# One macaron block on eight cores: the step orders of all four engines rewritten

## The diff under test

The four lists of `ORDER` hold the same steps in another order. No instruction is added or taken away by hand; which PSUM bank a projection's product uses follows from TensorE's list, and the table loads of ScalarE follow from the order of its functions. The core of the diff:

```diff
     "tensor": parsed("""
-        wsum.0 wsum.1 keep.0 T.0.0 T.0.1 keep.1 keep.2 wsum.2 up.0.0 up.0.1 up.0.2 T.1.0 up.0.3 T.1.1 up.0.4
...
-        c.2.3 B.1.0 c.2.4 c.3.0 ds.1.0 decays.0 decays.1 c.3.1 c.3.2 c.3.3 decays.2 decays.3 decays.4 decays.5
-        c.3.4 decays.6 decays.7 decays.8 decays.9 decays.10 decays.11 decays.12 decays.13 seg.2.0 decays.14
-        decays.15 X.2.0 z.3.0 X.2.1 X.2.2 c.3.5 ct.2.0 decays.16 X.2.3 B.2.0 z.3.1 xt.0 decays.17 ds.2.0 bg.0
-        decays.18 decays.19 skipx.0 tds.0 xt.1 yst.0 yoff.0 z.3.2 xt.2 bg.1 diag.0 yst.1 yoff.1 tds.1 turn.0
...
+        keep.0 wsum.0 wsum.1 T.0.0 T.0.1 keep.1 keep.2 wsum.2 up.0.0 up.0.1 T.1.0 T.1.1 up.0.2 up.0.3 down.0.0
...
+        c.2.1 c.2.2 c.2.3 c.2.4 c.3.0 decays.0 decays.1 decays.2 decays.3 c.3.2 c.3.1 decays.4 decays.5 decays.6
+        decays.7 decays.8 decays.9 decays.10 decays.11 c.3.3 decays.12 decays.13 z.3.0 decays.14 decays.15 c.3.4
+        decays.16 decays.17 c.3.5 decays.18 decays.19 seg.2.0 ds.1.0 z.3.2 X.2.2 X.2.1 X.2.3 X.2.0 z.3.1 B.2.0
+        xt.0 xt.1 bg.0 ds.2.0 yoff.0 xt.2 yst.0 bg.1 tds.0 skipx.0 diag.0 yoff.1 yst.1 xt.3 turn.0 bg.2 tds.1
...
     "vector": parsed("""
-        stats.F.0 aggr.F.0 var.F.0 thr.0 quant.0 thr.1 quant.1 xlo.0.0 xlo.0.1 stats.F.1 aggr.F.1 var.F.1 thr.2
-        hid.0.0 hid.0.1 quant.2 stats.F.2 hid.0.2 hid.0.3 aggr.F.2 var.F.2 hid.0.4 hid.0.5 stats.F.3 aggr.F.3
...
-        conv.1.4.3 state.0 xnlo.3.0 xnlo.3.1 w.1 xwl.1.1 xwl.1.0 dts.3.0 dts.3.1 xwl.1.2 conv.2.0.0 xwl.1.3
-        conv.2.0.1 conv.2.1.0 conv.2.0.2 conv.2.1.1 conv.2.0.3 conv.2.1.2 dts.3.8 conv.2.1.3 dts.3.9 conv.2.3.0
-        dts.3.10 conv.2.2.0 dts.3.11 conv.2.2.1 dts.3.12 dts.3.13 conv.2.3.1 dts.3.14 conv.2.2.2 dts.3.15
-        dts.2.8 dts.3.16 dts.2.9 dts.3.17 conv.2.3.2 conv.2.2.3 conv.2.4.0 dts.2.10 conv.2.3.3 conv.3.0.0
...
-        conv.3.4.0 conv.3.0.3 conv.3.4.1 conv.3.3.1 conv.3.4.2 conv.3.3.2 conv.3.2.3 conv.3.3.3 conv.3.4.3 w.2
-        xwl.2.1 xwl.2.0 ct.2.0 xwl.2.2 conv.3.5.0 xwl.2.3 conv.3.5.1 conv.3.5.2 conv.3.5.3 xdt.0 state.2 g.0 m.0
-        xdt.1 t2.0 t1.0 g.1 s.0 xdt.2 y.0 gate.0 m.1 t2.1 t1.1 g.2 ms.0 s.1 y.1 gate.1 t2.2 m.2 t1.2 g.3 xdt.3
...
+        thr.0 stats.F.0 aggr.F.0 var.F.0 quant.0 thr.1 stats.F.1 aggr.F.1 xlo.0.0 var.F.1 quant.1 xlo.0.1 thr.2
+        quant.2 hid.0.0 hid.0.1 stats.F.2 aggr.F.2 var.F.2 hid.0.2 stats.F.3 aggr.F.3 hid.0.3 hid.0.4 var.F.3
...
+        xnlo.3.0 xnlo.3.1 conv.1.4.2 conv.1.4.3 state.0 dts.3.0 dts.3.1 ct.2.0 w.1 xwl.1.3 xwl.1.0 xwl.1.1
+        xwl.1.2 dts.3.8 dts.3.9 dts.3.10 conv.2.0.0 dts.3.11 conv.2.0.1 dts.3.12 dts.3.13 conv.2.1.0 dts.3.14
+        conv.2.0.2 dts.3.15 dts.2.8 dts.3.16 dts.2.9 dts.3.17 conv.2.1.1 conv.2.0.3 conv.2.1.2 conv.2.2.0
...
+        conv.3.1.2 conv.3.2.3 conv.3.3.0 conv.3.1.3 conv.3.4.0 conv.3.3.1 conv.3.4.1 conv.3.3.2 conv.3.5.0
+        conv.3.3.3 conv.3.5.1 conv.3.4.2 conv.3.5.2 conv.3.4.3 conv.3.5.3 state.1 w.2 xwl.2.2 xwl.2.1 xwl.2.3
+        xwl.2.0 xdt.0 g.0 xdt.1 state.2 t2.0 m.0 t1.0 xdt.2 g.1 s.0 y.0 gate.0 t2.1 m.1 g.2 t1.1 s.1 ms.0 xdt.3
...
     "scalar": parsed("""
-        abs.0 abs.1 apply.F.0 abs.2 xhi.0.0 xhi.0.1 sig.0.0 sig.0.1 apply.F.1 hhi.0.0 hhi.0.1 sig.0.2 xhi.1.0
...
-        B.1.0 dts.2.5 csig.2.0 dts.2.6 csig.2.1 dts.2.7 c.2.4 c.3.0 stack.0 csig.2.2 csig.2.3 decays.0 decays.1
-        decays.2 decays.3 c.3.1 c.3.2 decays.4 decays.5 c.3.3 decays.6 decays.7 decays.8 decays.9 c.3.4
-        decays.10 decays.11 decays.12 decays.13 seg.2.0 decays.14 decays.15 csig.2.4 z.3.0 csig.3.0 csig.3.1
-        c.3.5 csig.3.2 csig.3.3 B.2.0 z.3.1 csig.3.4 csig.3.5 decays.16 decays.17 w3last decays.18 btok.0
-        decays.19 xb.0 z.3.2 btok.1 xb.1 sqr.0 btok.2 z.3.3 gt.0 xb.2 sqr.1 gt.1 btok.3 xb.3 gt.2 apply.F.4
...
+        abs.0 abs.1 apply.F.0 xhi.0.0 xhi.0.1 abs.2 apply.F.1 sig.0.0 sig.0.1 hhi.0.0 hhi.0.1 xhi.1.0 sig.0.2
...
+        c.2.2 c.2.3 c.2.4 c.3.0 decays.0 decays.1 stack.0 decays.2 decays.3 c.3.1 decays.4 decays.5 decays.6
+        decays.7 decays.8 decays.9 c.3.2 decays.10 decays.11 decays.12 decays.13 c.3.3 decays.14 decays.15
+        decays.16 decays.17 c.3.4 c.3.5 decays.18 decays.19 seg.2.0 z.3.0 csig.2.0 csig.2.1 csig.2.2 csig.2.3
+        csig.2.4 z.3.2 csig.3.0 csig.3.1 csig.3.2 csig.3.3 csig.3.4 csig.3.5 B.2.0 z.3.1 btok.0 xb.0 btok.1 xb.1
+        sqr.0 gt.0 btok.2 xb.2 sqr.1 gt.1 xb.3 btok.3 z.3.3 apply.F.4 gt.2 xhi.4.0 xhi.4.1 sqr.2 sqr.3 gt.3
...
     "gpsimd": parsed("""
-        make.0 make.1 make.2 pow.F.0 pow.F.1 wimup hlo.0.0 hlo.0.1 xlo.1.0 hlo.0.2 xlo.1.1 hlo.0.3 pow.F.2 clear
-        hlo.0.4 wiscale hlo.0.5 pow.F.3 hlo.1.0 make.3 hlo.1.1 xlo.2.0 hlo.1.2 xlo.2.1 pow.M.0 hlo.1.3 hlo.1.4
-        hlo.1.5 xnlo.0.0 xnlo.0.1 hlo.2.0 dts.0.0 dts.0.1 xlo.3.0 hlo.2.1 hlo.2.2 xlo.3.1 hlo.2.3 make.4
-        silu.0.0 silu.0.1 hlo.2.4 pow.M.1 make.5 dts.0.14 hlo.2.5 silu.0.2 hlo.3.0 dts.0.17 silu.0.3 xnlo.1.0
-        xnlo.1.1 hlo.3.1 bmask.0 hlo.3.2 dts.1.0 hlo.3.3 dts.1.1 hlo.3.4 bmask.1 hlo.3.5 silu.0.4 silu.1.0
-        pow.M.2 silu.1.1 pow.M.3 silu.1.2 dts.1.14 xnlo.2.0 xnlo.2.1 dts.1.17 silu.1.3 bmask.2 bmask.3 dts.2.0
-        silu.1.4 dts.2.1 dts.2.14 decay.1 dts.2.17 decay.2 xw.0 xu.0 sd.0 xu.1 sum.0 xw.1 sd.1 xu.2 sum.1 xw.2
...
+        make.0 make.1 make.2 make.3 make.4 make.5 pow.F.0 pow.F.1 wimup hlo.0.0 hlo.0.1 pow.F.2 hlo.0.2 xlo.1.0
+        xlo.1.1 hlo.0.3 wiscale hlo.0.4 hlo.0.5 pow.F.3 xlo.2.0 hlo.1.0 hlo.1.1 pow.M.0 hlo.1.2 xlo.2.1 hlo.1.3
+        clear hlo.1.4 hlo.1.5 xnlo.0.0 xnlo.0.1 xlo.3.0 xlo.3.1 dts.0.0 dts.0.1 hlo.2.0 pow.M.1 hlo.2.1 hlo.2.2
+        hlo.2.3 silu.0.0 silu.0.1 hlo.2.4 hlo.2.5 silu.0.2 dts.0.14 hlo.3.0 dts.0.17 silu.0.3 hlo.3.1 silu.0.4
+        xnlo.1.0 xnlo.1.1 hlo.3.2 hlo.3.3 dts.1.0 dts.1.1 hlo.3.4 hlo.3.5 pow.M.2 bmask.0 bmask.1 pow.M.3
+        silu.1.0 dts.1.14 xnlo.2.0 silu.1.1 dts.1.17 xnlo.2.1 silu.1.2 silu.1.3 silu.1.4 decay.1 dts.2.0 dts.2.1
+        bmask.2 bmask.3 dts.2.14 dts.2.17 decay.2 xu.0 xw.0 xu.1 sd.0 sum.0 xw.1 xu.2 sd.1 sum.1 xw.2 rs.0 sd.2
+        sum.2 rs.1 xu.3 pow.F.4 sum.3 rs.2 rs.3 pow.F.5 hlo.4.0 hlo.4.1 pow.F.6 hlo.4.2 hlo.4.3 hlo.4.4 hlo.4.5
```

More of the change, by code:

```diff
@@ L94 @@
-        X.0.2 up.3.5 X.0.3 c.1.0 down.3.0 c.1.1 down.3.1 c.1.2 down.3.2 down.3.3 down.3.4 down.3.5 c.1.3 B.0.0
-        c.1.4 t.2.0 t.2.1 ds.0.0 t.3.0 t.3.1 seg.1.0 dt.2.0 X.1.0 dt.3.0 X.1.1 c.2.0 X.1.2 X.1.3 c.2.1 c.2.2
-        c.2.3 B.1.0 c.2.4 c.3.0 ds.1.0 decays.0 decays.1 c.3.1 c.3.2 c.3.3 decays.2 decays.3 decays.4 decays.5
-        c.3.4 decays.6 decays.7 decays.8 decays.9 decays.10 decays.11 decays.12 decays.13 seg.2.0 decays.14
-        decays.15 X.2.0 z.3.0 X.2.1 X.2.2 c.3.5 ct.2.0 decays.16 X.2.3 B.2.0 z.3.1 xt.0 decays.17 ds.2.0 bg.0
@@ new lines @@
+        up.0.4 up.0.5 down.0.1 down.0.2 wnorm.0.0 up.1.0 up.1.1 T.2.0 down.0.3 down.0.4 down.0.5 T.2.1 up.1.2
+        up.1.3 down.1.0 down.1.1 up.1.4 up.1.5 t.0.0 down.1.2 t.0.1 up.2.0 up.2.1 down.1.3 T.3.0 T.3.1 down.1.4
+        down.1.5 dt.0.0 c.0.0 c.0.1 up.2.2 up.2.3 down.2.0 c.0.2 down.2.1 up.2.4 up.2.5 c.0.3 c.0.4 up.3.0
+        down.2.2 up.3.1 up.3.2 t.1.0 down.2.3 down.2.4 t.1.1 down.2.5 seg.0.0 up.3.3 X.0.3 X.0.2 up.3.4 X.0.0
+        dt.1.0 up.3.5 X.0.1 c.1.0 c.1.1 down.3.0 down.3.1 down.3.2 down.3.3 down.3.4 down.3.5 B.0.0 c.1.2 t.2.0
@@ new lines @@
+        t.2.1 c.1.3 c.1.4 ds.0.0 t.3.0 t.3.1 dt.3.0 seg.1.0 ct.2.0 dt.2.0 X.1.3 X.1.0 X.1.2 B.1.0 X.1.1 c.2.0
+        c.2.1 c.2.2 c.2.3 c.2.4 c.3.0 decays.0 decays.1 decays.2 decays.3 c.3.2 c.3.1 decays.4 decays.5 decays.6
+        decays.7 decays.8 decays.9 decays.10 decays.11 c.3.3 decays.12 decays.13 z.3.0 decays.14 decays.15 c.3.4
+        decays.16 decays.17 c.3.5 decays.18 decays.19 seg.2.0 ds.1.0 z.3.2 X.2.2 X.2.1 X.2.3 X.2.0 z.3.1 B.2.0
+        xt.0 xt.1 bg.0 ds.2.0 yoff.0 xt.2 yst.0 bg.1 tds.0 skipx.0 diag.0 yoff.1 yst.1 xt.3 turn.0 bg.2 tds.1
@@ L104 @@
+        skipx.1 diag.1 yoff.2 out.0 yst.2 bg.3 turn.1 skipx.2 diag.2 out.1 tds.2 turn.2 z.3.3 skipx.3 yst.3
+        yoff.3 T.4.0 diag.3 T.4.1 out.2 turn.3 up.4.0 up.4.1 out.3 up.4.2 up.4.3 tt.0 up.4.4 up.4.5 tt.1
+        down.4.0 down.4.1 down.4.2 up.5.0 down.4.3 up.5.1 up.5.2 down.4.4 up.5.3 up.5.4 down.4.5 up.5.5 down.5.0
+        down.5.1 down.5.2 down.5.3 down.5.4 down.5.5
     """),
     "vector": parsed("""
-        stats.F.0 aggr.F.0 var.F.0 thr.0 quant.0 thr.1 quant.1 xlo.0.0 xlo.0.1 stats.F.1 aggr.F.1 var.F.1 thr.2
@@ L117 @@
-        conv.1.4.3 state.0 xnlo.3.0 xnlo.3.1 w.1 xwl.1.1 xwl.1.0 dts.3.0 dts.3.1 xwl.1.2 conv.2.0.0 xwl.1.3
-        conv.2.0.1 conv.2.1.0 conv.2.0.2 conv.2.1.1 conv.2.0.3 conv.2.1.2 dts.3.8 conv.2.1.3 dts.3.9 conv.2.3.0
-        dts.3.10 conv.2.2.0 dts.3.11 conv.2.2.1 dts.3.12 dts.3.13 conv.2.3.1 dts.3.14 conv.2.2.2 dts.3.15
-        dts.2.8 dts.3.16 dts.2.9 dts.3.17 conv.2.3.2 conv.2.2.3 conv.2.4.0 dts.2.10 conv.2.3.3 conv.3.0.0
-        dts.2.11 conv.2.4.1 dts.2.12 stack.1 conv.2.4.2 conv.2.4.3 dts.2.13 conv.3.0.1 conv.3.1.0 conv.3.0.2
@@ L122 @@
```

(25 more changed lines are left out.)

31 lines of the change are left out of this document (17 added, 14 removed).

## The program it belongs to

```python
x = x + 0.5 * ffn(layernorm(x))              # w1, w2: 256 -> 704, w3: 704 -> 256, all quantized to -1, 0, 1
x = x + mamba(layernorm(x))
x = x + 0.5 * ffn(layernorm(x))
def ffn(x):   return bitlinear(sigmoid(bitlinear(x, w1)) * bitlinear(x, w2), w3)
def quantize(w): return clip(round(w / (mean(abs(w)) + 1e-8)), -1, 1)
def mamba(h):
    z, xBC, dt = split(h @ W_in * mup)       # 512, 512 + 128 + 128, 64 heads
    xBC = silu(conv_b + sum(conv_w[:, k] * xp[:, k:k + L] for k in range(4)))
    dt = softplus(dt + dt_bias); dA = exp(-dt * exp(A_log))
    state = state * dA + (dt * x) outer B    # for each token
    y = state . C + D * x
    g = y * silu(z); return (g * rsqrt(mean(g * g) + 1e-5) * norm_w) @ W_out
# x is [2, 2048, 256], float32
```

## Where the time went without the edit

| what | us |
|---|---|
| time, median of 3 runs | 234.01 (233.56 to 234.36) |
| profiled execution: span of the slowest core | 231.8 |
| spans of the eight cores | 229.9 to 231.8 |
| TensorE busy | 196.0 (85%) |
| ScalarE busy | 177.9 (77%) |
| VectorE busy | 176.9 (76%) |
| GpSimd busy | 142.7 (62%) |

### One profiled run, no edit

How to read it: one execution, slowest core, us unless ns; L and a number is a source line. 1 busy time by engine, 2 the same in 40 slices (tenths; PEclk the granted TensorE clock), 3 DMA queues, 4 the chain that set the end, 5 groups by cost and what they waited for, 6 DMA issues and landing times.

```text
span 231.8 us, 6105 instructions; the slowest of 8 cores (229.9 to 231.8 us)
## 1 busy us (share of the span) xinstructions
PE 196.0 (85%) x1889; PEld 124.8 (54%) x1889; DVE 176.9 (76%) x417; ACT 177.9 (77%) x356; POOL 142.7 (62%) x167
## 2 busy tenths in 40 slices
...
GB/s 115 255 272 274 154 62 6 0 3 0 0 3 3 0 0 3 1 3 3 0 1 3 0 0 3 3 0 3 0 0 7 4 3 3 0 3 3 3 4 91
DMA packets 9456, 7.47 MB, mean 32 GB/s; under 512 B 4752, under 2 KB 8528, under 8 KB 9424
## 3 DMA queue, kind: packets, MB, share of 16 engines
...
...
## 4 chain that ended last, share of the span: by engine, by line
PE 60%; issue 11%; DVE 10%; POOL 6%; ACT 6%; DMA 5%; SPq 0%; DVEq 0%; ACTq 0%; POOLq 0%
PE bank L537 17%; PE bank L571 9%; DMA dec<-w2T_in 5%; PE bank L724 3%; PE bank L1182 3%; PE bank L1081 3%; PE bank L701 3%; PE bank L1219 2%; PE bank L715 2%; POOL shared L675 2%; PE bank L1159 2%; DVE xc_light L1006 2%; PE bank L1149 2%; PE bank L580 2%; PE bank L1196 2%
## 5 line engine op out<-in xcount | busy, mean ns | idle before, releaser
L537 PE MATMUL bank<-shared,w12T 128*128 128x512 f16 x176 | 41.4, 379 | 1.5 <-DVE shared L660 1.4
L1006 DVE SCALAR_TENSOR_TENSOR xc_light<-bank,cw,xc_light 128x509 f32<-128x509 f32 (+2 forms) x45 | 33.5, 745 | 0.5 <-issue 0.2
L675 POOL TENSOR_TENSOR shared<-shared 128x512 f16<-128x512 f32 (+1 forms) x24 | 28.6, 1195 | 4.4 <-ACT shared L669 4.3
L724 PE MATMUL bank<-xnT,wi 128*128 128x512 f16 x126 | 29.8, 379 | 1.7 <-DVE seam L979 1.6
L537 PEld LDWEIGHTS bank<-shared,w12T 128*128 128x128 f16 x176 | 16.8, 98 | 19.3 <-issue 2.4
L571 PE MATMUL bank<-w3T,shared 128*128 128x256 f16 (+1 forms) x192 | 24.0, 272 | 0.2 <-POOL shared L675 0.2
L660 DVE SCALAR_TENSOR_TENSOR shared<-bank,shared 128x512 f32<-128x512 f32 (+1 forms) x24 | 16.4, 684 | 7.9 <-ACT shared L651 5.6
L571 PEld LDWEIGHTS bank<-w3T,shared 128*128 128x128 f16 (+1 forms) x192 | 18.4, 97 | 6.4 <-issue 1.5
L1237 ACT ACTIVATE XB<-xdt 32x128 f32<-32x128 f32 x64 | 19.6, 307 | 2.3 <-PE bank L1182 1.6
L724 PEld LDWEIGHTS bank<-xnT,wi 128*128 128x128 f16 x126 | 11.9, 98 | 14.4 <-issue 3.1
L487 POOL TENSOR_TENSOR rstdF<-vepsF,mhalf 128x4 f32<-128x4 f32 (+2 forms) x7 | 6.2, 886 | 20.3 <-DVE vepsF L478 20.3
...
## 6 DMA issues: line engine op xcount, KB each, us to landing
...
```

What stands on the lines that cost most here:

```text
L537: ins = nc.tensor.matmul(dst[0:n, :], w12T[:, k, col:col + n], xsplit[f][j][:, k, 0:pass_tokens(f)], start=(k == 0 and j == 0), stop=(k == ...
L675: nc.gpsimd.tensor_tensor(low, src, high, ALU.subtract).then_inc(hlo_ready, 1)
L724: ins = nc.tensor.matmul(dst[:], wi16[jw][:, k, col:col + P], xnT[:, jx, k, :], start=(i == 0), stop=(i == len(PRODUCTS) - 1))
L1006: ins = nc.vector.scalar_tensor_tensor(out=dst[:, shift:], in0=src[:, 0:UNIT - shift], scalar=cw[:, n, tap:tap + 1], in1=dst[:, shift:], o ...
```

## A guess before measuring

The prediction took the kernel before the scan as bound by turns: VectorE with ScalarE close behind, earlier GpSimd, VectorE and TensorE together. 234.0 - 3.3 - 1.5 + 1.6 = 230.8 us, scan and second FFN at zero; range 226.8 to 235.2.

## On the chip

Run time went up by 5.5%.

| what | before | after |
|---|---|---|
| time, median | 233.78 us | 247.29 us |
| ratio of the times | | 1.0552, 95% interval 1.0491 to 1.0612 |
| profiled execution, span of the slowest core | 231.8 us (core 7) | 245.2 us (core 0) |
| spans of the eight cores | 229.9 to 231.8 us | 241.9 to 245.2 us |
| mean granted TensorE clock of a core | 0.996 to 1.000 | 0.948 to 0.979 |

The account below looks back on a forecast made before the run.

Parts of the forecast that it names:

- The decays start sooner and the first product with the mask no longer waits for them.: Before the scan: grouping all twenty decays before any Silu saves ScalarE 5.1 us of table loads; booked -3.3 us.
- I book only VectorE's idle time there: Around the decays: VectorE still has convolution work, so the gain is about 2.8 us idle, plus half a microsecond at scan's entry.
- The masks on GpSimd, -1.5 us.: First FFN: token masks move into GpSimd's idle head, two block masks behind low halves; half of TensorE's 3.1 us idle gained.
- The head, +1.6 us: Kernel's start: VectorE takes statistics (1.40 us) and third quantization (2.83 us) earlier, delaying first up products, partly caught up; +1.6 us.
- The way to slower that was named,: At the head, 1.40 + 2.83 us wholly lost; VectorE's convolutions hold later gain to 1.5 us: 236.7 us; slower 0.21.

## Looking back

### Why the prediction was wrong: the decays were not what the scan waited for

The forecast was 230.8 us, 3 us faster; measured was 247.3 us, 13.5 us slower. The main cause is the order between 138 and 169 us, which puts behind the last decay the work that the scan needs. With the new order in that stretch alone, and nearly all else old, the kernel took 243.97 us, 10.5 us over the kernel before; with the new order everywhere behind 107 us it took 244.52 us. One piece of it was isolated: the state product of unit 1 moved behind the decays costs 4.5 us by itself in the kernel before (238.12 us). The other 6 us of the stretch are read from the traces, not isolated.

That stretch is enough for most of the loss, but in the whole change it is not alone. On core 0 the decays already begin 9.6 us late, and the stretch adds 6.2 us up to the scan's first mask product. With the new order behind 107 us these two are 5.2 and 7.3 us, with the stretch alone 1.2 and 8.1 us. No run has the whole change with this stretch alone put back. Two kernels with this stretch old and one earlier stretch new began their decays 11.3 and 11.9 us late and their first mask product 15.8 and 10.7 us late, so the old order does not make a late start of the decays good.

*"The decays start sooner and the first product with the mask no longer waits for them."* This is the step that failed. Two of its facts came true. ScalarE lost four table loads of 1.28 us (356 instructions became 352), and the twenty decays take 20.4 us from first to last product where they took 29.7 us on the same core. But they started 9.6 us late, waiting for the decay rates from a VectorE that was busy 24.7 of the 25.5 us ahead of them. And what the old order did ahead of them and between them had to be done somewhere: five Silus of unit 2, six of the own unit, a gate's product, unit 2's transposes and the state products of units 1 and 2. The new order put it behind the last decay, in series, and with it a second gate's product of 1.46 us that used to follow the own unit's first transposes. On core 0 these transposes come 9.1 us after the last decay product's end, where they came 5.6 us ahead of its start, and the first product with the mask 17.2 us after that start, where it was 1.8 us. A row that shows an engine going back and forth between two tables shows a cost, 5.1 us here, but not that the cost lies on the path; the question to ask was what the alternation bought. It bought an early start for everything that the scan needs beside the decays.

*"I book only VectorE's idle time there."* Its idle time, about 2.8 us, was taken as what could be gained. VectorE got more of it in one place and more work time in another. With the stretch from 138 to 169 us alone exchanged, it was busy only 5.7 of the 12 us from 150 to 162 us, against 11.5 before, since the projection products that feed its last convolution stood behind blocks of decays. In the whole change it was instead full up to 167 us. Some of its steps ran longer: the softplus step of 128x256 elements took 765 ns on the mean where it took 417 ns, 5.6 us in sixteen of them, 3.2 us of that from 82 to 89 us and 2.4 us between 114 and 143 us.

*The masks on GpSimd, -1.5 us.* They moved as said, the 2 us piece to 8.0 us, where GpSimd is idle. No gain shows: the own unit's first FFN ended 7.1 us late on core 0 (3.9 us as the median of the cores), not early. What the masks were worth by themselves stays open, since no run moves them alone. Taking half of TensorE's idle time as a gain had no wait behind it.

*The head, +1.6 us:* the second unit's statistics and the third quantization move ahead on VectorE. They moved as said, but two other moves were not in the term. The first threshold step of the quantization now stands ahead of the first unit's statistics, which begin at 13.4 us instead of 10.1 on core 0; that is 3.2 of the 4.8 us by which the first up product is late there, and the third quantization comes only behind it. Later the first residual is 2.3 us late and the second 6.2 us. The parameters' scaling (6.4 us there, 3.3 us before) had moved between two hidden products, and TensorE waited 2.6 us for the next one; but putting the scaling back gave 246.66 us, no difference that can be told, so this wait does not explain the loss. How much of the head reaches the end is bounded from one side only: with the old first part the kernel took 244.52 us, so 2.8 us, near what was booked.

*The clock was not in the sum.* The kernel before holds 2.4 GHz on every core to within 4 us of its end. The new one drops to half (1.2 GHz) for 13.6 us on core 0 ahead of its end, in or just after TensorE's gaps at 56 to 59, 125 to 128 and 144 to 147 us; a gap of 3.0 us at 88 us left the clock up. Twelve projection products took 3.57 us behind the last of the three, against 2.75 us at full clock. The Trainium skill, "TensorE: Matmul & The Clock Gate", section "What's actually happening", says that the array falls to 4/8 of its pulses when it has been idle; the trace agrees, 0.5 in each of these stretches. In the forecast idle time of TensorE was something to be won; here it has a price of its own: with the one state product moved, the kernel was 1.4 us late at the fifth decay product, by the slower clock, and 4.9 us at the last one, the 3.7 us product now standing between them.

*The way to slower that was named,* 4.2 us lost at the head and little gained later (236.7 us), had the right sign but fell 10.6 us short, and in the wrong place: with the old order up to 107 us the kernel still took 244.52 us.

What stays open: how the 6 us divide between the serial work behind the decays, the late inputs of the last convolution and the half clock; and what makes the decays begin 9.6 us late, of which 7.1 us are there at the own unit's residual. The stretch costs can't be added: exchanged one by one they come to 16.8, about 11 and 10.5 us, against 13.5 us for all together.
